# Shorter attention windows, one more projection in the first stage, and the last four tiles mixed partly on TensorE

### Which function is being tuned?

```python
def attn(x):                       # causal, ALiBi
    qkv = x @ Wqkv                 # 32 heads of q, one k, one v
    scores = einsum('bqhd,bkd->bhqk', q, k) * d ** -0.5
    scores = where(causal, scores + slope[h] * (pos_k - pos_q), NEG_INF)
    return (einsum('bhqk,bkd->bqhd', softmax(scores), v)).reshape(B, S, H) @ Wo

def ffn(x):                        # four streams of 1024 per token
    x_norm = x * rsqrt(mean(x * x) + RMS_EPS)
    H_res = sinkhorn(x_norm @ W_res.T + base, iters=50)    # 4 x 4 per token
    H_pre, H_post = softmax(x_norm @ W_pre.T + b0), softmax(x_norm @ W_post.T + b1)
    H_res = (1 - g) * I + g * H_res
    y = einsum('btnc,btn->btc', x_streams, H_pre) @ W_branch
    return einsum('btij,btjc->btic', H_res, x_streams) + y * H_post   # per stream

x = x + attn(ln(x))
x = x + ffn(ln(x))
x = x + ln(x) @ weight.T + bias
x = x + ffn(ln(x))
```

### What was edited?

The mask windows `NW` are cut, and the host lays the keys out relative to the core, so that block `b` is `b` tiles behind the query tile on each core; missing tiles at the start of the sequence are zeros, and their column of ones in the values is zero (`valid`). Heads 0 and 1 are both projected in the first stage (`P1_Q`), which shifts the ring of weight buffers, and the casts of later weights are paced by the columns of work in the jobs. In the streams of the first twelve tiles ScalarE's operations are issued in smaller steps (`first_terms`, `norm_apply` in two halves).

The last four tiles get their own buffers. TensorE forms the weighted sum of the streams with diagonal f32 matrices that ScalarE makes of the identity (`dpre`), under the iterations, and the branch product follows there. After the coefficients TensorE forms mixed streams 2 and 3 with diagonal matrices (`dmix`), VectorE mixes streams 0 and 1, ScalarE makes the first terms and the branch terms of streams 2 and 3, and each half of a tile is stored as it is finished.

```diff
-MB = 35
+MB = 32
 LN_EPS = 1e-5
 RMS_EPS = 1.1920929e-07
 TAU_INV = 10.0
 SINK_ITERS = 50
 SLOPES = [2.0 ** (-0.25 * (h + 1)) for h in range(NH)]
-NW = [min(S // 128, math.ceil((208.0 / s) / 128.0) + 5) for s in SLOPES]
+NW = [min(S // 128, math.ceil((208.0 / s + 127.0) / 128.0)) for s in SLOPES]
...
+def fill_end(h):
+    return JLAST[h] - (2 if JLAST[h] - JFIRST[h] >= 4 else 1)
 def make_fill():
     fill = [[] for _ in range(NJ)]
-    for h in range(1, NH):
-        a, z = JFIRST[h - 1], JLAST[h - 1] - 2
+    for h in range(2, NH):
+        a, z = JFIRST[h - 1] if h > 2 else 0, fill_end(h - 1)
...
+P1_Q = [list(range(NF * (n - 9) // 12, NF * (n - 8) // 12)) if n >= 9 else []
+        for n in range(NX + 1)]
...
+def slot_of(k):
+    return (k if k < 6 else k - 6 if k < 8 else (k - 2) % RING)
+def fills_of(k):
+    return sum(1 for m in range(k + 1) if slot_of(m) == slot_of(k))
 LOAD_AT = [[] for _ in range(NJ)]
-for _q in range(RING, NQUARTER):
-    LOAD_AT[QUARTER_JOB.get(_q - RING, 0)].append(_q)
+for _q in range(8 + RING, NQUARTER):
+    LOAD_AT[QUARTER_JOB[_q - RING]].append(_q)
...
+def make_pace():
+    cols, moved, clock, units = [], [], 0, 0
+    for n in range(NJ):
+        clock += 256 * len(JOBS[n][1]) + 1024 * len(FILL[n])
+        units += len(LOAD_AT[n])
+        cols.append(clock)
+        moved.append(units)
+    total = PIECES + moved[-1] / 4.0
+    out, first, last = [], cols[3], cols[NJ - 9]
+    for n in range(4, NJ):
+        want = total * min(1.0, (cols[n] - first) / (last - first)) - moved[n] / 4.0
+        while len(out) < PIECES and len(out) < want:
+            out.append(n)
+    return out + [NJ - 1] * (PIECES - len(out))
+PIECE_JOB = make_pace()
...
+    tin = [at("tin0", [128, D], F32, 6 * KB), at("tin1", [128, D], F32, 22 * KB),
+           xbuf[:, 0, :], xbuf[:, 1, :]]
+    tout = [at("tout0", [128, D], F32, 38 * KB), at("tout1", [128, D], F32, 54 * KB),
+            xbuf[:, 2, :], tin[0]]
+    ysb = at("ysb", [128, 4, 1024], F32, 70 * KB)
+    dpre = at("dpre", [128, 16, 128], F32, 191.75 * KB)
+    dmix = at("dmix", [128, 2, 8, 128], F32, 199.75 * KB)
...
+            for k in range(2):
+                sp.wait_ge(s_tm, 10 * u + 8 + 2 * k)
+                sp.dma_start(y[128 * (4 + u):128 * (5 + u), 2048 * k:2048 * (k + 1)],
+                             tout[u][:, 2048 * k:2048 * (k + 1)]).then_inc(d_to, 16)
...
+        for k in range(6, 8):
+            g.wait_ge(s_fq, k - 5)
+            load_quarter(k)
...
+        for k in range(8, 8 + RING):
+            if k >= 16:
+                g.wait_ge(s_fq, 8)
...
+        for u in range(4):
+            g.wait_ge(d_xst[u], 16 * 16)
+            g.wait_ge(d_xst[u + 4], 16 * 16)
+            if u == 2:
+                g.wait_ge(d_xo[out_slot(10)], 16 * stores_of_slot(10))
+            if u == 3:
+                g.wait_ge(d_xo[out_slot(9)], 16 * stores_of_slot(9))
+            g.dma_start(tin[u][:, :], x3_d[128 * (4 + u):128 * (5 + u), :]).then_inc(d_ti[u], 16)
...
-            if f == 0 and h == 1:
+            if f == 0 and h == 2:
                 pe.wait_ge(s_kve, NX)
-            banks = psq0 if h == 0 else psq
+            banks = psq0 if h < 2 else psq
...
-            if 10 <= n < 26:
-
-                q_piece(0, 2 * (n - 10))
-                q_piece(0, 2 * (n - 10) + 1)
+            for k in P1_Q[n]:
+                q_piece(k // NF, k % NF)
...
+        def stream_sum(u):
+            if u == 0:
+                pe.wait_ge(s_me, NEV)
+            if u >= 2:
+                pe.wait_ge(s_xh, 12 + u - 1)
+            pe.wait_ge(s_pd, u + 1)
+            pe.wait_ge(d_ti[u], 16)
+            for n in range(4):
+                for half in range(2):
+                    c0 = 1024 * n + 512 * half
+                    ins = pe.matmul(psD[u % 2][:, 512 * half:512 * (half + 1)],
+                                    dpre[:, 4 * u + n, :], tin[u][:, c0:c0 + 512],
+                                    start=(n == 0), stop=(n == 3))
+            ins.then_inc(s_px, 1)
+        def mix_streams(u):
+            if u == 0:
+                pe.wait_ge(s_xh, 16)
+            if u == 1:
+                pe.wait_ge(s_yc, 4)
+                pe.wait_ge(s_lx, 4)
+                pe.wait_ge(s_xe, 16)
+            if u >= 2:
+                pe.wait_ge(s_tm, 10 * (u - 1))
+            pe.wait_ge(s_md, u + 1)
+            for k in range(2):
+                for n in range(4):
+                    for half in range(2):
+                        c0 = 1024 * n + 512 * half
+                        ins = pe.matmul(psD[2 * (u % 2) + k][:, 512 * half:512 * (half + 1)],
+                                        dmix[:, u % 2, 4 * k + n, :], tin[u][:, c0:c0 + 512],
+                                        start=(n == 0), stop=(n == 3))
+                ins.then_inc(s_tp, 1)
...
-            for t16 in range(16):
+            for t16 in range(12):
                 yield stream_t_due(t16)
                 stream_transposes(t16)
                 yield stream_t_due(t16) + 2.0
                 branch(t16)
+            yield START[4] + 30.0
+            stream_sum(0)
+            for u in range(4):
+                if u < 3:
+                    stream_sum(u + 1)
+                stream_transposes(12 + u)
+                branch(12 + u)
+            for u in range(4):
+                mix_streams(u)
...
+            if n == 21:
+                evict_q(0)
             if n < NX:
                 evict_even(n)
-            if n == 27:
-                evict_q(0)
+        evict_q(1)
...
-            if n == JLAST[h] - 2 and h + 1 < NH:
+            if h >= 1 and n == fill_end(h) and h + 1 < NH:
...
+        def last_tiles():
+            act.wait_ge(s_hp, 1)
+            act.wait_ge(s_mm, NEV)
+            for u in range(4):
+                for n in range(4):
+                    ins = act.activation(dpre[:, 4 * u + n, :], ident[:], AF.Identity,
+                                         scale=hpp[:, u, 0, n:n + 1])
+                ins.then_inc(s_pd, 1)
+            for u in range(4):
+                act.wait_ge(s_px, u + 1)
+                act.wait_ge(s_tx, 12 + u)
+                act.activation(xp_bf[:], psD[u % 2][:], AF.Identity, bias=mb4[:, u:u + 1],
+                               scale=r4[:, u:u + 1]).then_inc(s_xh, 1)
+                stream_evict(12 + u)
+                act.wait_ge(s_y, 12 + u + 1)
+                act.copy(ysb[:, u, :], psy[:]).then_inc(s_yc, 1)
+            def diagonals(u):
+                if u >= 2:
+                    act.wait_ge(s_tp, 2 * (u - 1))
+                for i in range(2, 4):
+                    for j in range(4):
+                        ins = act.activation(dmix[:, u % 2, 4 * (i - 2) + j, :], ident[:],
+                                             AF.Identity,
+                                             scale=cf[:, u, 4 * i + j:4 * i + j + 1])
+                ins.then_inc(s_md, 1)
+            def own_terms(u):
+                if u == 2:
+                    act.wait_ge(d_xo[out_slot(11)], 16 * stores_of_slot(11))
+                if u == 3:
+                    act.wait_ge(s_tf, 2)
+                    act.wait_ge(s_tp, 2)
+                    act.wait_ge(s_tm, 6)
+                for i in range(2):
+                    act.activation(tout[u][:, 1024 * i:1024 * (i + 1)],
+                                   tin[u][:, 1024 * i:1024 * (i + 1)], AF.Identity,
+                                   bias=bi[:, u, i:i + 1],
+                                   scale=cf[:, u, 5 * i:5 * i + 1]).then_inc(s_tf, 1)
+            def branch_terms(u):
+                act.wait_ge(s_yc, u + 1)
+                for i in range(2, 4):
+                    act.activation(tout[u][:, 1024 * i:1024 * (i + 1)], ysb[:, u, :],
+                                   AF.Identity, bias=bi[:, u, i:i + 1],
+                                   scale=hpp[:, u, 1, i:i + 1]).then_inc(s_tb, 1)
+            act.wait_ge(s_hc, 4)
+            diagonals(0)
+            own_terms(0)
+            diagonals(1)
+            branch_terms(0)
+            own_terms(1)
+            branch_terms(1)
+            own_terms(2)
+            diagonals(2)
+            branch_terms(2)
+            own_terms(3)
+            diagonals(3)
+            branch_terms(3)
...
-        def norm_apply(t8):
-            act.wait_ge(s_nmb, t8 + 1)
-            if t8 >= 1:
-                act.wait_ge(s_tn, 4 * t8)
-            act.activation(lnb[:], xbuf[:, out_slot(t8), :], AF.Identity, bias=mbn[:],
-                           scale=rn[:]).then_inc(s_na, 1)
+        def norm_apply(t8, due):
+            for k in range(2):
+                if k == 0:
+                    act.wait_ge(s_nmb, t8 + 1)
+                    if t8 >= 1:
+                        act.wait_ge(s_tn, 4 * t8)
+                act.activation(lnb[:, 2048 * k:2048 * (k + 1)],
+                               xbuf[:, out_slot(t8), 2048 * k:2048 * (k + 1)], AF.Identity,
```

(158 more changed lines are left out.)

6 lines of the change are left out of this document (3 added, 3 removed).

### What did one profiled run look like?

The page is one execution under the profiler, slowest core; times in us unless marked ns, Lnnn a source line. Parts: engine busy times, 40 slices in busy tenths (PEclk is TensorE's granted clock), DMA queues, the critical chain, the costliest instruction groups (busy, mean ns, idle before and its releaser), DMA issues.

```text
span 2519.2 us, 50492 instructions; the slowest of 8 cores (2491.3 to 2519.2 us)
## 1 busy us (share of the span) xinstructions
PE 2162.4 (86%) x18802; PEld 1328.0 (53%) x18802; DVE 1681.9 (67%) x3157; ACT 1195.9 (47%) x1587; POOL 122.5 (5%) x240
## 2 busy tenths in 40 slices
PE   3778899999999999998999999889999999986021
PEld 3777666667776777776544444444444444443000
DVE  5879555667776777778211178963887658872897
ACT  4879644556655666666322323554145432432021
POOL 0000111111111111100000000000000000000000
PEclk9999999999999999999999999999999999998566
DMA  8988697888979987843666686867767766684013
GB/s 237 289 263 293 134 131 102 114 116 114 119 115 119 127 121 118 119 85 75 234 212 217 203 269 197 278 206 234 234 219 247 237 222 225 221 290 163 0 71 129
DMA packets 87262, 447.15 MB, mean 177 GB/s; under 512 B 10640, under 2 KB 10800, under 8 KB 59952
## 3 DMA queue, kind: packets, MB, share of 16 engines
q0 software_dynamic: 26656, 173.33, 36.7%
q1 hardware_dynamic: 60368, 270.59, 33.7%
HBM read 482.98 MB, written 136.32 MB: 246 GB/s over the span
## 4 chain that ended last, share of the span: by engine, by line
PE 65%; DVE 14%; issue 8%; ACT 6%; DMA 6%; DVEq 0%; ACTq 0%; SPq 0%; POOL 0%; POOLq 0%
PE psm L752 29%; PE psq L651 16%; PE pss L677 7%; PE pv L691 7%; DVE probs L1171 2%; DVE bn L1120 2%; DMA xt<-xk 2%; PE psy L814 2%; ACT ln_bf L888 1%; DMA xt<-xq 1%; DVE xbuf L1369 1%; DMA wkv_bf<-wkv 1%; DVE Tb L1307 1%; PE psF L776 1%; DVE ub L1305 1%
## 5 line engine op out<-in xcount | busy, mean ns | idle before, releaser
L752 PE MATMUL psm<-wsl,actT 128*128 128x512 bf16 x4096 | 938.4, 384 | 2.5 <-DMA wsl<-wbt_bf_d 2.5
L1171 DVE TENSOR_TENSOR probs<-pss,mask 128x1024 f32<-128x1024 f32 (+6 forms) x630 | 585.8, 954 | 213.7 <-PE pss L677 183.4
L935 ACT ACTIVATE probsT<-probs 128x1024 bf16<-128x1024 f32 (+1 forms) x480 | 498.9, 1044 | 381.6 <-DVE probs L1171 373.6
L752 PEld LDWEIGHTS psm<-wsl,actT 128*128 128x128 bf16 x4096 | 393.7, 99 | 462.9 <-issue 38.3
L651 PE MATMUL psq<-lnT_own,wq_bf 128*128 128x512 bf16 x2048 | 512.1, 380 | 0.0
L1184 DVE TENSOR_TENSOR xs<-psm,xs 128x512 f32<-128x512 f32 x128 | 87.8, 687 | 343.5 <-PE psm L752 214.0
L691 PEld LDWEIGHTS pv<-vt,probsT 128*128 128x128 bf16 x3783 | 251.3, 98 | 118.7 <-issue 25.5
L691 PE MATMUL pv<-vt,probsT 128*128 128x129 bf16 x3783 | 296.0, 221 | 16.9 <-ACT probsT L935 8.0
L677 PE MATMUL pss<-q_bf,kfm 128*128 128x128 bf16 x3783 | 291.4, 220 | 18.7 <-ACT q_bf L914 7.2
L951 ACT ACTIVATE xb<-xs,nm 128x512 bf16<-128x512 f32 x128 | 92.2, 721 | 411.3 <-DVE xs L1184 411.2
L651 PEld LDWEIGHTS psq<-lnT_own,wq_bf 128*128 128x128 bf16 x2048 | 183.5, 98 | 144.4 <-issue 1.7
(11 more groups left out here) (138 smaller groups left out, 1600.6 us busy)
## 6 DMA issues: line engine op xcount, KB each, us to landing
wsl<-wo_bf_d SPq DMA_DIRECT2D x64, 1024.0 KB, 7.0
wsl<-wbt_bf_d SPq DMA_DIRECT2D x64, 1024.0 KB, 7.3
xt<-xk SPq DMA_DIRECT2D x24, 2048.0 KB, 10.3
wq_bf<-wq POOLq DMA_DIRECT2D x128, 256.0 KB, 7.8
wo_bf_d<-wo POOLq DMA_DIRECT2D x32, 1024.0 KB, 12.4
wbt_bf_d<-wbt POOLq DMA_DIRECT2D x32, 1024.0 KB, 11.1
x_d<-xs SPq DMA_DIRECT2D x128, 256.0 KB, 8.2
xbuf<-x_d POOLq DMA_DIRECT2D x16, 2048.0 KB, 12.1
```

The lines of the kernel that those rows point to most:

```text
L752: ins = pe.matmul(psm[t][:], actT[st % 2][:, f, 128 * t:128 * (t + 1)], wsl[k % 4][:, ff, :], start=(f == 0), stop=(f == NF - 1 and st < 2))
L935: act.activation(probsT[:, n % 3, 0:w], probs[:, n % 2, 0:w], AF.Exp, scale=SLOPES[h]).then_inc(s_ex, 1)
L1171: ins = v.tensor_tensor(probs[:, n % 2, 128 * pos:128 * (pos + cnt)], pss[n % 2][:, 128 * pos:128 * (pos + cnt)], mask[:, 128 * b:128 * (b ...
```

### What were the times without the change?

| what | value |
|---|---|
| time, median of 3 runs | 2525.05 us (2509.42 to 2828.56) |
| the profiled execution | 2520.93 us, its span 2519.2 us on the slowest core |
| TensorE matmul busy | 2162.4 us (86%) |
| VectorE busy | 1681.9 us (67%) |
| ScalarE busy | 1195.9 us (47%) |
| big products, line 752, 128x512 bf16, x4096 | 938.4 us busy |
| addition of the mask, line 1171, x630 | 585.8 us busy, mean 954 ns |
| stream mixing, line 1369, 128x1024 f32, x192 | 232.1 us busy, mean 1278 ns |

### What was predicted before the run?

It took TensorE to bound the attention stage and VectorE the tail. Sum: 2525 - 36 (attention) - 2 (ScalarE steps) - 34 (tail mixing and sums) - 6 (last stores) = 2447 us, range 2407 to 2487.

### Faster or slower?

Faster: a run takes 3.4% less time than it did.

The kernel takes 2432.11 us (median of 4 runs, 2428.68 to 2434.25), against 2509.42 and 2525.05 us before: ratio 0.9661, 95% interval 0.9606 to 0.9715, so 3.4% less. Two of the four runs before were disturbed (over 2828 us), and such runs are left out of all ratios and medians from here on. The profiled execution took 2432.48 us, its span is 2430.9 us.

A forecast was written before the change was run, and what follows sets the result against it.

The forecast's parts named there:

- 6 us for the end of the kernel: End of the tail: smaller last stores save 6 us more.
- 36 us for attention: Attention stage: net saving of 36 us from fewer key blocks and the moved projection, less 8 us given back.
- 34 by mixing on TensorE and moving the sums: Tail: 59 us of f32 matmuls and 3 to start replace 96 us of VectorE work, 34 us less.
- The price of an f32 matmul: Tail, TensorE: four times the bf16 matmul's 0.23 us, taken as a bound of 0.92 us; 64 take 59 us.
- 31 for 337 key blocks: Attention: windows shrink from 3783 to 3446 key blocks, at 0.093 us a block worth 31 us.
- 12.6 for the projection moved to the first stage: Attention: head 1's projection, 12.6 us, moves into the first stage, where TensorE is busy 90.2 of 110 us.
- 8 given back: First stage and head 2's weights: scattered idle time and weights needed just when buffers come free cost 8 us.
- The feared clock: Tail: clock stays 0.50, 64 matmuls take 118 us, first stage eats attention's gain, about 2530 us; slower 0.02.
- The finer steps of ScalarE: Middle stages: finer steps of ScalarE bring 2 us.

The follow-up runs named there:

- the same chip with the casts in place: 100 unused bf16 matmuls added before the mixing of the last four tiles, against the kernel after: 2422.49 us, ratio 0.9676 to the kernel before.
- three other variants without them: Kernel after with old windows (ratio 0.9759), with head 1's projection back in attention (0.9724), with half the weight casts after attention (1.0706); ratios to the kernel before.

### Why the prediction came near in the total and missed in its terms

The prediction summed 2447 us in a range of 2407 to 2487; measured were 2432.11 us. It named the two places where the gain came from, and for both the direction and the engine that sets the pace hold. Two steps failed: it took 6 us for the end of the kernel, which gave 12.4, and its 36 us for attention came from two wrong sizes that partly cancelled. Of the 15 us between 2447 and 2432, 8 lie in the base: the sum started from 2525.05, and the two undisturbed runs before average 2517.2.

1. **Main cause: the last four tiles.** Of the 82.3 us by which the median core is shorter, 47.3 are here. Expected were 40 (34 by mixing on TensorE and moving the sums, 6 by smaller stores). From the last coefficient to the end it was 113.7 us before and 66.4 after. With only this part put back the kernel took 2483.76 us and its tail 113.1. With all mixing on VectorE, and sums and branch still under the iterations, the tail was 83.5 us: 18.8 us come from the moved sums and branch, 11.5 from the new end, 17.1 from the diagonal matmuls.
2. **The price of an f32 matmul.** The prediction had no row for it and took four times the bf16 one, 0.92 us, 59 us for 64. Measured from start to start are 0.858 us at a granted clock of 1.00, four times the 0.216 us of a bf16 one of this shape. The Trainium skill ("FP8 and Floating Point Precision", TensorE Precision Notes) counts four passes for true FP32; the trace agrees with 0.858 against 0.216. At 1.00 all 64 take 55 us; the first 32 start after 26.7 idle us at a lower clock, and so the 64 took 58.2. That 59 came so near is partly luck: each matmul was priced too high, and the slower start was left out. TensorE sets the pace of the tail: VectorE waits 1.81 us for it in each of the last three tiles.
3. **Failed: the end of the kernel.** Expected were 6 us from smaller last stores; measured are 12.4. From the last arithmetic to the end it was 16.7 us before and 4.3 after. Of the 16.7, 6.6 are the store of 2 MB, issued by GpSimd, and 9.2 are the DRAIN of GpSimd's program, which could only begin once that store had landed. After, 1 MB takes 3.9 us to land, and because SyncE issues it, GpSimd's program and its DRAIN have ended before, under the iterations. So most of the gain is the change of the engine that stores, which the prediction didn't have, and the size of the store gives some 3 us. The two were not tried apart. This is 6.4 of the 7.3 us by which the tail beat the forecast.
4. **Failed in its terms: attention.** Expected were 36 us net (31 for 337 key blocks, 12.6 for the projection moved to the first stage, 8 given back). Measured are 31.8. Both pieces of work were priced too low, because they were priced by their share of the chain of waits, which counts only what lies on it: 0.093 us a block, where eight blocks take 0.45 us for scores and 0.46 for values on TensorE, 0.114 each. With the old windows alone TensorE was busy 36.6 us longer (0.109 a block), with the projection alone put back 14.4 us longer. But the stage was only 27.0 us longer with the old windows, because a shorter stage idles more: TensorE's idle time with nothing to wait for was 9.1 us before, 20.4 after, 11.9 with the old windows, 31.6 with the projection put back. Before to after, TensorE's busy time in the stage fell by 47.7 us (871.1 to 823.4) and its idle time grew by 15.5 (33.5 to 49.0), where 8 had been given back.
5. **What that idle time is.** It is TensorE waiting for its own instructions. The trace shows them as packets of 16 KB on a DMA queue of the kind "instruction", on core 1 one for every 257 records of TensorE. After, 62 of these idle times in the eight cores' attention stages are longer than 1 us (18 of the 20.4 us at the median core), and each of the 62 ends 2.2 to 3.1 us after such a packet starts; before it is 29 of 29. Casting 64 MB of weights in this stage fills the DMA engines. With half of the casts moved out, this idle time was 7.2 us, against 16.7 on the same chip with the casts in place, and the stage took 851.9 us against 866.6, at a DMA share near 0.5 in place of 0.79. So it is shown that the casts delay the instructions. Why a shorter stage has more of it is only in part shown: the DMA share rose from 0.76 with the old windows to 0.83, more than the same bytes in 3% less time would make it, and it rose to 0.87 with the projection put back, although that stage is longer. Fullness alone isn't enough either: from 290 to 450 us the share after is 0.87 and this idle time 0.1 us.
6. **The give-back was put in the wrong place.** The prediction looked for it in the first stage, whose scattered idle time took the second projection in for nothing (it ends at 282.7 and 283.1 us), and in weights needed at once, which cost 3 to 5 us. Putting the projection back cost 19.8 us of attention, more than its 14.4 us of work, again through late instructions.
7. **The feared clock.** The way to a slower kernel was a clock of 0.50 through all mixing, for about 2530 us; its own terms (a tail 25 us longer and no gain in attention) add up to 2542 at least. It did not happen, but two of eight cores mixed at a granted clock of 0.81 from 2380 us on and their tails took 74 and 76 us; one of them was the slowest core, some 10 us over what the other six needed there. 100 matmuls laid into the idle time before gave no such core, but neither had three other variants without them, so the cause of 0.81 is open.
8. The finer steps of ScalarE between the products: expected 2 us, the products' stages are 3.4 us shorter. This was not tried alone, and the variants, whose product stages are the same, differ by 2 us there among themselves.

### What carries over to other kernels?

When an engine alone does the end of a kernel, look first at what of it doesn't need the last result: moving sums and the branch under the iterations gave 19 us here, the matmuls with diagonal f32 matrices 17, although they fill TensorE for 58 us. Look also at what runs behind the last store: here 9 us were the DRAIN of the engine that had issued it, and an engine that finishes early leaves none of that at the end. Where background transfers keep the DMA engines busy under a compute stage, the work taken out of the stage (37 us) need not be the time gained (27 us): the difference stood in the profile as idle time with no releaser, and the packets of the instruction queue showed what it waited for. Price removed work by the engine's own durations over a repeated pattern, not by its share of the chain.

### What did the runs show of the hardware that was not expected?

- TensorE waited for its instructions where casts filled the DMA engines. Over the attention stage at the median core this is 7.2 us at a DMA share of 0.51, 9.1 at 0.75, 11.9 at 0.76, 16.7 at 0.79, 20.4 at 0.83 and 31.6 at 0.87; it grows with the share, but not in proportion to it. After, the longest single gap is 4.5 us. The chain of waits of core 1 after shows one, in the middle of eight value products, and the DMA queues from 771 to 776 us show one packet of 16 KB of instructions (packets, MB, share of 16 engines):

```profile
771.39 0.06 PE pv L780
771.45 4.34 issue
775.79 0.63 PE pv L780 x7
```

```profile
q8 instruction: 1, 0.02, 1.2%
```

  That packet started at 773.42. From 769.7 to 773.1 all 16 DMA engines were in packets of 32 KB of GpSimd's queue, which carries the casts, 4.2 to 5.4 us each; TensorE went on 2.4 us after its instructions began to move.
- GpSimd's DRAIN at the end of its program took 9.2 us before, after its last store had landed, and the span of the kernel ended only behind it.
- 32 casts of 1 MB behind the attention stage held up the plain loads of weights so far that the four issued beside them took 225.2 us to land at the median (6.7 us after), with DMA busy 0.99 and only 132 GB/s moved.
- A 128x512 f32 matmul is shown as two records and takes 0.86 us, four times the bf16 one.
